# A fused attention and feed-forward block on eight cores: another order of the first loads, of the last steps of odd heads, and of the feed-forward pieces

## The chip, the cores and the metric

The kernel runs on the 8 cores of one Trainium2 chip, which form two dies of four. Each core takes one batch entry and a quarter of its query rows; nothing is exchanged between the cores while the kernel runs. The metric is the device time of the slowest core in microseconds. Engines: PE is TensorE (PEld its weight loads), DVE is VectorE, ACT is ScalarE, POOL is GpSimd, SP is SyncE, which here only issues DMAs.

## The reference

A block of attention and a gated feed-forward part, each with a layer norm ahead of it and one behind, in float32:

```python
x = x + _layernorm(attn(_layernorm(x), W_Q, W_K, W_V, W_O))   # x: (2, 1024, 512), 16 heads of 128, causal
x = x + _layernorm(ffn(_layernorm(x), w1, w3, w2))            # 512 -> 1365 -> 512
```

In `attn`, q, k and v are products of the normed tokens with one weight matrix per head, the scores are scaled by 1/sqrt(128) and masked above the diagonal, softmax weighs v, and each head's result is multiplied by its own output matrix and added up. In `ffn`, each weight matrix is replaced by its ternary form (round(w / s) clipped to -1..1, times s, where s is the mean of |w| over the whole matrix), and the result is silu(x w1) * (x w3) w2.

## The kernel before, in words

**Numbers.** Float32 values are split into a high part (rounded to the fast matmul type, by ACT) and a low part (value minus high part, by DVE or POOL), and a product is three matmuls: high x high, high x low, low x high (`TERMS`). So every operand of PE passes through two engines first, a `_hi` step on ACT and a `_lo` step on DVE or POOL.

**Order.** Every engine has its program written out by hand. A core holds 1,024 tokens as 8 tiles of 128 x 512 (`xin`), two tiles of queries (256 rows), and 16 heads; two heads make a pair, which shares one load of V weights. The lists `steps` (PE), `vector_steps` (DVE) and `scalar_steps` (ACT and POOL) give the order per head, with these names: S scores, T transposing the probabilities, K and Q the next head's keys (two halves) and queries, V the next pair's values, Z weighing values (first four of eight key tiles), Y weighing the raw tokens with both heads' probabilities for the last four key tiles, W the V weights on Y, O the output matrix. An even head ends with Z and the first V step; an odd head ends with Y(0), Y(1), Z, Y(2), Y(3), the second V step, W of the even head, W of the odd head, and four O steps. Semaphores count finished steps in these orders (`USE`, `FREED`, `SPLIT`).

**Banks.** V, Q, the first keys half and one O step take two accumulator banks in turn (`RING`, `take_turn`, which waits until DVE has emptied the bank). The second keys half uses `score[2]`, Z and W use `accum[2]` (even heads) and `score[1]` (odd heads).

**The start.** SP (lines 419 to 428) issues x tiles 0 and 1, the V weights of pair 0 (512 KB), x tiles 2 to 5, keys and queries weights of head 0, x tiles 6 and 7, the mask, and then what has to wait for a buffer. DVE computes the statistics of each tile (L688, L691), POOL the reciprocal deviation (L467, L470) and, for tiles 2 to 7, a shift (L476). DVE norms tiles 0 and 1 itself (L695), ACT norms tiles 2 to 7 (L557). PE transposes each tile (L937) into one of five banks, ACT and DVE empty it (L562, L700). Of V's first weights ACT makes the high part in two halves (L592), DVE the low part of the first half (L774), POOL that of the second (L502). PE's order is: two transposes, a group of 12 V matmuls (L984) and a transpose four times, the first keys half (L954), two transposes, the second keys half, queries (L966). Then the heads begin with S (L1004).

**A head.** After S, DVE takes the row maxima (L799, L803, L807), ACT the exponentials with their sums (L624), PE transposes them (L1015), ACT and DVE split them (L630, L813). K, Q and V results are split by ACT (L583) and DVE (L710, L707); Y and W sums by ACT (L639, L634) and two DVE operations each (L765, L767). O is added into `acc` by DVE (L858).

**Feed-forward pieces.** The ternary forms are prepared by DVE while the heads run: 33 sums of |w| (`abs_sum`, L744, one tensor_reduce over 128 x 512 each) in heads 1 to 6, then 22 cuts (`ternary`, two operations, L754 and L756) in heads 7 to 13. `ROOM` says behind which step of a head DVE takes how many sums and how many cuts; the DVE program runs them in order, between the attention's operations:

```python
ABS_COUNT = {1: 6, 2: 8, 3: 8, 5: 6, 6: 5}
CUT_FROM, CUT_TO = 7, 14
ROOM = {("S", 2): (1, 1), ("K", 1): (2, 1), ("V", 0): (5, 1), ("Y", 3): (2, 2), ("V", 1): (3, 1)}
```

Here ("V", 0) is an even head's V step, ("V", 1) and ("Y", 3) are steps of odd heads, ("S", 2) and ("K", 1) of all. After the heads the feed-forward part itself runs on PE (L1167, L1181, L1193).

Of the kernel before, what the change touches and what calls it, by code (L numbers as in the profile page):

```python
# [50 lines left out]
EARLY = (("V", 0, 0), ("V", 0, 1), ("K", 0, 0), ("K", 0, 1), ("Q", 0, 0))  # L51
# [30 lines left out]
def vector_steps(h):  # L82
# [15 lines left out]
    return order + mean + [*y, ("V", h // 2 + 1, 1), ("W", h - 1, 0), ("W", h, 0), ("O", h - 1, 0), ("O", h - 1, 1),  # L98
# [3 lines left out]
def scalar_steps(h):  # L102
# [15 lines left out]
    order += [*y, ("V", h // 2 + 1, 1), ("W", h - 1, 0), ("W", h, 0)]  # L118
# [20 lines left out]
RING = [op for op in PE_ORDER if op[0] in ("Q", "V") or op[0] == "K" and op[2] == 0  # L139
# [3 lines left out]
ROOM = {("S", 2): (1, 1), ("K", 1): (2, 1), ("V", 0): (5, 1), ("Y", 3): (2, 2), ("V", 1): (3, 1)}  # L143
# [12 lines left out]
def ternary_pieces(h):  # L156

    n, heads = h - CUT_FROM, CUT_TO - CUT_FROM
    return list(range(n * CUTS // heads, (n + 1) * CUTS // heads)) if 0 <= n < heads else []


def block_kernel(nc, x, xq, mask_in, wkqo, wv, w1, w3, w2, out):
    ctx = ExitStack()
    with ctx:
# [105 lines left out]
        s_kq_in, s_kq_hi, s_kq = sem("s_kq_in"), sem("s_kq_hi"), sem("s_kq")  # L270
        s_o_in, s_o_hi, s_o = sem("s_o_in"), sem("s_o_hi"), sem("s_o")
        s_v_in, s_v_hi, s_v = sem("s_v_in"), sem("s_v_hi"), sem("s_v")

        s_v0_hi, s_v0 = sem("s_v0_hi"), [sem(f"s_v0_{n}") for n in range(2)]
# [17 lines left out]
        def bank(op):  # L292
# [3 lines left out]
            if kind == "K":  # L296
                return score[2]
# [38 lines left out]
        def result_places(op):  # L336
# [7 lines left out]
            return qt[:, 0, :], qt[:, 1, :], bank(op)[:, 0:ROWS]  # L344

# [42 lines left out]
        def _(sp):  # L388
# [3 lines left out]
            def load_kq(n):  # L392

                if n:
                    sp.wait_ge(s_kq, n)
                sp.dma_start(raw_kqo[:, 0:2 * D], wkqo[n, :, 0:2 * D]).then_inc(s_kq_in, 16)
# [58 lines left out]
        def _(pool):  # L455
# [23 lines left out]
            def kq_lo(n):  # L479
                pool.wait_ge(s_kq_hi, n + 1)  # L480
                nc.gpsimd.tensor_tensor(w_kqo[:, n % 2, 1, 0:2 * D], raw_kqo[:, 0:2 * D], f32(w_kqo[:, n % 2, 0, 0:2 * D]),  # L481
# [17 lines left out]
            for n in range(2):  # L499
                x_rstd_of(n, 1)  # L500
            pool.wait_ge(s_v0_hi, 2)
            nc.gpsimd.tensor_tensor(w_v[:, 0, 1, v_half(1)], raw_v[:, v_half(1)], f32(w_v[:, 0, 0, v_half(1)]), ALU.subtract  # L502
                                    ).then_inc(s_v0[1], 1)
            for n in range(2, 4):
                x_rstd_of(n, 1)
                x_shift_of(n)
            for n in range(4, KT, 2):
                x_rstd_of(n, 2)
                x_shift_of(n)
                x_shift_of(n + 1)  # L510
                if n == 4:
                    kq_lo(0)
            v_lo(1)
            kq_lo(1)
# [38 lines left out]
        def _(act):  # L553
            def x_norm(n):

                act.wait_ge(s_xshift, n - 1)
# [8 lines left out]
            def kq_hi(n):  # L565
                act.wait_ge(s_kq_in, 16 * (n + 1))
                nc.scalar.activation(w_kqo[:, n % 2, 0, 0:2 * D], raw_kqo[:, 0:2 * D], ACT.Copy).then_inc(s_kq_hi, 1)  # L567
# [8 lines left out]
            def v_hi(pair):  # L576
                act.wait_ge(s_v_in, 16 * (pair + 1))
# [12 lines left out]
            act.wait_ge(s_v_in, 16)  # L590
            for half in range(2):
                nc.scalar.activation(w_v[:, 0, 0, v_half(half)], raw_v[:, v_half(half)], ACT.Copy).then_inc(s_v0_hi, 1)  # L592
            x_hi(0)
            x_hi(1)
            x_norm(2)
            x_hi(2)
            x_norm(3)
            kq_hi(0)
            x_hi(3)
            x_norm(4)  # L600
            result_hi(("V", 0, 0))
            x_norm(5)
            x_hi(4)
            x_norm(6)
            result_hi(("V", 0, 1))
            x_hi(5)
            x_norm(7)
            x_hi(6)
            result_hi(("K", 0, 0))
            x_hi(7)  # L610
            v_hi(1)
            kq_hi(1)
            result_hi(("K", 0, 1))
            result_hi(("Q", 0, 0))
# [68 lines left out]
        def _(dve):  # L683
# [13 lines left out]

            def x_lo(n):
# [60 lines left out]
            def split_sums(hi, lo, main, cross, free):  # L759
# [13 lines left out]
            dve.wait_ge(s_v0_hi, 1)  # L773
            nc.vector.tensor_tensor(w_v[:, 0, 1, v_half(0)], raw_v[:, v_half(0)], f32(w_v[:, 0, 0, v_half(0)]), ALU.subtract  # L774
                                    ).then_inc(s_v0[0], 1)
# [9 lines left out]
            x_lo(4)  # L785
            result_lo(("V", 0, 1))
            for n in range(5, KT):
                x_lo(n)
            for op in EARLY[2:]:
                result_lo(op)  # L790
            dve.wait_ge(s_mask, 16)

            for h in range(HEADS):
                sums, cuts = ABS_COUNT.get(h, 0), ternary_pieces(h)
                for op in vector_steps(h):
# [68 lines left out]
                    n_sums, n_cuts = ROOM.get((op[0], op[2]), (0, 0))  # L864
                    if h == MEANS and op[0] in ("S", "K"):
                        n_cuts = 0
# [58 lines left out]
        def _(pe):  # L925
            pe.wait_ge(s_const, 2)

            def x_transpose(n):
                if n < 2:
                    pe.wait_ge(s_xn0, n + 1)  # L930
                else:
                    pe.wait_ge(s_xn, n - 1)
# [15 lines left out]
            def keys(op):  # L948
                head, half = op[1], op[2]
                if half == 0:  # L950
# [158 lines left out]
            for n in range(2, 6):  # L1109
                values(("V", 0, n // 2 - 1), [n % 2])  # L1110
                x_transpose(n)
            pe.wait_ge(s_kq, 1)
            keys(("K", 0, 0))
            for n in range(6, KT):
                x_transpose(n)
            pe.wait_ge(s_xlo, KT)
            keys(("K", 0, 1))
            queries(("Q", 0, 0))

            for h in range(HEADS):  # L1120
                for op in steps(h):
# [7 lines left out]
                    elif op[0] == "Q":  # L1129
                        queries(op)  # L1130
                    elif op[0] == "V":
# [131 lines left out]
```

## Time and profile before

| | us |
|---|---|
| median of 2 runs | 389.21 (388.24 to 390.18) |
| the profiled execution, its own time | 389.7 |
| its span on the slowest core (core 1) | 387.9 |
| spans of the eight cores | 383.2 to 387.9 |
| PE busy | 361.9 |
| DVE, ACT, POOL busy | 257.7, 164.0, 95.3 |

The span runs from a core's first to its last instruction; the own time also holds what lies around it. The views of the trace that are used: the timeline of one engine (start, duration, engine, line, operation, output and inputs; in brackets the idle time just before and the instruction that ended it), the chain of waits that ended last (followed back from the last instruction to what released each step, printed in order of time), groups of instructions by line, and stretches of time with each engine's busy time and the granted clock of PE (1.00 is 2.4 GHz, 0.50 is 1.2 GHz). Rows are of core 1 where nothing else is said.

### The profile page before, as it was taken

What the parts mean: (1) busy time and instruction counts of PE and PEld (TensorE: products, weight loads), DVE (VectorE), ACT (ScalarE), POOL (GpSimd) and SP (SyncE); (2) the same over time, 40 slices, a digit from 0 to 9 for tenths busy, and PEclk for the clock granted to TensorE, in tenths of its full rate; (3) what the DMA queues carried; (4) which work ended last, traced back from release to release, by engine and by line L of the source; (5) the groups of instructions that cost most, each with busy time, mean ns of one, the idle gap of its engine ahead of it and who ended that gap; (6) DMA issues with size and microseconds to landing.
All of it is one profiled execution on the core that took longest, in us unless ns stands there. A gap on an engine that the chain in (4) does not pass through costs nothing.

```text
span 387.9 us, 5527 instructions; the slowest of 8 cores (383.2 to 387.9 us)
## 1 busy us (share of the span) xinstructions
PE 361.9 (93%) x2142; PEld 317.2 (82%) x2142; DVE 257.7 (66%) x537; ACT 164.0 (42%) x335; POOL 95.3 (25%) x84
## 2 busy tenths in 40 slices
PE   5889999998989999998999999999999998889994
PEld 5867989896878888887889898989897987668883
DVE  4553456866676467756785778577857865767875
ACT  3573662362535263526343625362436234431420
POOL 3632632230321231223023302330233002102001
PEclk9689989999999999999999999999999999989998
DMA  8625965111209220121112011211021104400001
GB/s 209 197 83 154 294 221 202 39 46 52 81 18 331 88 69 12 56 83 38 44 56 82 29 54 56 81 29 54 2 82 31 51 2 138 187 2 1 2 0 54
DMA packets 8362, 32.08 MB, mean 83 GB/s; under 512 B 912, under 2 KB 912, under 8 KB 7696
## 3 DMA queue, kind: packets, MB, share of 16 engines
q1 hardware_dynamic: 8336, 31.72, 26.0%
q8 instruction: 17, 0.28, 0.3%
q14 instruction: 9, 0.07, 0.1%
HBM read 31.20 MB, written 0.52 MB: 82 GB/s over the span
## 4 chain that ended last, share of the span: by engine, by line
PE 76%; DVE 14%; ACT 5%; DMA 2%; issue 1%; POOL 0%; SPq 0%; POOLq 0%; DVEq 0%
PE accum L984 12%; PE score L954 11%; PE accum L954 8%; PE tp L1059 6%; PE accum L966 6%; PE score L1004 5%; PE score L1167 4%; PE tp L1015 3%; PE accum L1091 3%; PE tp L1091 3%; PE tp L1061 3%; PE score L1015 2%; DVE small L744 2%; PE accum L1193 2%; PE accum L1038 2%; DVE values L710 2%
## 5 line engine op out<-in xcount | busy, mean ns | idle before, releaser
L624 ACT ACTIVATE probs<-score,small 128x512 f32<-128x512 f32 x48 | 32.8, 686 | 64.7 <-DVE small L799 49.2
L486 POOL TENSOR_TENSOR w_kqo<-raw_kqo,w_kqo 128x512 fp32r<-128x512 f32 x16 | 20.8, 1301 | 146.0 <-ACT w_kqo L571 146.0
L984 PE MATMUL accum<-w_v,tokens 128*128 128x256 f32 x384 | 52.8, 296 | 3.0 <-DVE tokens L700 3.0
L984 PEld LDWEIGHTS accum<-w_v,tokens 128*128 128x128 f32 x384 | 49.8, 202 | 3.2 <-DVE tokens L700 3.2
L954 PE MATMUL score<-tokens,w_kqo 128*128 128x512 f32 x192 | 48.7, 404 | 1.9 <-DVE tokens L700 1.9
L954 PE MATMUL accum<-tokens,w_kqo 128*128 128x512 f32 x192 | 46.7, 393 | 0.0
L954 PEld LDWEIGHTS score<-tokens,w_kqo 128*128 128x128 f32 x192 | 36.4, 196 | 9.4 <-DVE tokens L700 2.1
L954 PEld LDWEIGHTS accum<-tokens,w_kqo 128*128 128x128 f32 x192 | 36.3, 190 | 7.5
L481 POOL TENSOR_TENSOR w_kqo<-raw_kqo,w_kqo 128x1024 fp32r<-128x1024 f32 x16 | 38.3, 2395 | 10.2 <-ACT w_kqo L567 10.2
L813 DVE TENSOR_TENSOR pt_low<-tp,pt_low 128x512 fp32r<-128x512 f32 x32 | 22.1, 692 | 27.5 <-ACT pt_low L630 25.4
L1004 PE MATMUL score<-keys,qt 128*128 128x512 f32 x144 | 36.5, 396 | 1.1 <-DVE qt L707 0.9
L496 POOL TENSOR_TENSOR w_v<-raw_v,w_v 128x1024 fp32r<-128x1024 f32 x7 | 16.8, 2400 | 72.1 <-ACT w_v L578 72.1
L1059 PE MATMUL tp<-by_rows 128*128 128x512 f32 (+1 forms) x116 | 32.5, 345 | 1.6 <-DVE by_rows L813 1.0
L1004 PEld LDWEIGHTS score<-keys,qt 128*128 128x128 f32 x144 | 26.5, 190 | 6.8 <-DVE qt L707 1.1
L710 DVE TENSOR_TENSOR keys<-score,keys 128x512 fp32r<-128x512 f32 x16 | 11.1, 692 | 29.1 <-ACT keys L583 29.1
L710 DVE TENSOR_TENSOR values<-accum,values 128x512 fp32r<-128x512 f32 x16 | 11.0, 690 | 25.6 <-ACT values L583 25.6
L966 PE MATMUL accum<-tokens,w_kqo 128*128 128x256 f32 x192 | 26.9, 289 | 0.0
L1061 PE MATMUL tp<-by_rows 128*128 128x256 f32 (+1 forms) x116 | 26.8, 250 | 0.0
L583 ACT ACTIVATE values<-accum 128x512 fp32r<-128x512 f32 x16 | 9.5, 596 | 40.8 <-PE accum L984 40.8
L1059 PEld LDWEIGHTS tp<-by_rows 128*128 128x128 f32 x116 | 21.8, 188 | 4.5 <-DVE y_rows L767 1.3
L639 ACT ACTIVATE y_rows<-tp 128x256 fp32r<-128x256 f32 x29 | 11.2, 385 | 31.4 <-PE tp L1061 31.4
L966 PEld LDWEIGHTS accum<-tokens,w_kqo 128*128 128x128 f32 x192 | 24.1, 190 | 0.1
(140 smaller groups left out, 724.6 us busy)
## 6 DMA issues: line engine op xcount, KB each, us to landing
ternary_f<-w SPq DMA_DIRECT2D x3, 2816.0 KB, 12.2
raw_kqo<-wkqo SPq DMA_DIRECT2D x16, 512.0 KB, 3.6
raw_v<-wv SPq DMA_DIRECT2D x8, 512.0 KB, 4.9
raw_kqo<-wkqo SPq DMA_DIRECT2D x16, 256.0 KB, 2.6
ternary_f<-x SPq DMA_DIRECT2D x8, 256.0 KB, 7.8
tokens_f<-w SPq DMA_DIRECT2D x1, 1536.0 KB, 8.2
tokens_f<-w SPq DMA_DIRECT2D x1, 1280.0 KB, 11.0
raw_v<-xq SPq DMA_DIRECT2D x1, 512.0 KB, 4.4
```

Of the source, the lines that this page charges most:

```text
L481: nc.gpsimd.tensor_tensor(w_kqo[:, n % 2, 1, 0:2 * D], raw_kqo[:, 0:2 * D], f32(w_kqo[:, n % 2, 0, 0:2 * D]), ALU.subtract).then_inc(s_kq, 1)
L486: nc.gpsimd.tensor_tensor(w_kqo[:, n % 2, 1, 2 * D:3 * D], raw_kqo[:, 2 * D:3 * D], f32(w_kqo[:, n % 2, 0, 2 * D:3 * D]), ALU.subtract).th ...
L624: nc.scalar.activation(probs[:, half_of(n)], score[n][:, :], ACT.Exp, bias=negmax[:, t:t + 1], scale=-1.0 if half == t else 1.0, accum_out ...
L710: nc.vector.tensor_tensor(lo, src, f32(hi), ALU.subtract).then_inc(s_acc_free, 1)
L813: nc.vector.tensor_tensor(lo, t_bank(op[2]), f32(hi), ALU.subtract).then_inc(s_t_free, 1)
L954: ins = nc.tensor.matmul(bank(op)[:, :], w_kqo[:, head % 2, a, c * E:(c + 1) * E], xnt[:, b, c, half_of(half)], start=(c == 0 and n == 0), ...
L966: ins = nc.tensor.matmul(dst, w_kqo[:, head % 2, a, D + c * E:D + (c + 1) * E], own[:, b, c, :, 0:OWN], start=(c == 0 and n == 0), stop=(c ...
L984: ins = nc.tensor.matmul(bank(op)[:, k * 2 * E:(k + 1) * 2 * E], xnt[:, a, c, q_tile(2 * part + k)], w_v[:, pair % 2, b, c * 2 * E:(c + 1) ...
L1004: ins = nc.tensor.matmul(score[tile + half][:, :], qt[:, a, q_tile(tile)], kt[:, b, half_of(half)], start=(n == 0), stop=(n == 2))
L1059: nc.tensor.matmul(sums[:, :, first:P], x_rows[:, 0, j, q_tile(c)], p[:, :, first:P], start=(j == 0), stop=False)
L1061: ins = nc.tensor.matmul(sums[:, 0:2, first:P], x_rows[:, 1, j, q_tile(c)], p[:, 0:2, first:P], start=False, stop=(j == HK - 1))
L1091: ins = nc.tensor.matmul(bank(op)[:, :], zt[:, h % 2, a, q_tile(t)], w_kqo[:, (h + 1) % 2, b, 2 * D:3 * D], start=(n == 0), stop=(n == 2))
```

## The change

The order of the loads: x tiles 0 to 3, the V weights in two halves, x tiles 4 and 5, the keys half of head 0's weights, x tiles 6 and 7, the queries half, the mask, head 1's weights (into `probs`, which is free until the first exponentials), then those with a wait; `w3` ahead of head 2's weights. DVE norms tiles 0 to 3, 6 and 7, ACT norms 4 and 5, and the shift is computed for these two alone; DVE makes the low parts of both V halves and of head 0's keys weights, POOL that of its queries weights. PE's order at the start becomes four transposes, the four V groups, four transposes, the first keys half, queries, the second keys half. The first keys half of head 0 leaves the ring of banks for `accum[2]`. In odd heads the second V step of PE is cut in two halves with W of the even head between them; on ACT and DVE the V step stands behind that W. The feed-forward pieces get other counts per head and other places.

```diff
-EARLY = (("V", 0, 0), ("V", 0, 1), ("K", 0, 0), ("K", 0, 1), ("Q", 0, 0))
+EARLY = (("V", 0, 0), ("V", 0, 1), ("K", 0, 0), ("Q", 0, 0), ("K", 0, 1))
+VECTOR_NORMS, SCALAR_NORMS = (0, 1, 2, 3, 6, 7), (4, 5)
...
-ABS_COUNT = {1: 6, 2: 8, 3: 8, 5: 6, 6: 5}
+ABS_COUNT = {1: 6, 2: 8, 3: 8, 5: 5, 6: 6}
-CUT_FROM, CUT_TO = 7, 14
+CUT_COUNT = {8: 5, 9: 2, 10: 5, 11: 3, 12: 5, 13: 2}
...
 (steps, PE)
-    return ahead + mean + [y[0], y[1], ("Z", h, 0), y[2], y[3], ("V", pair + 1, 1), ("W", h - 1, 0), ("W", h, 0),
+    return ahead + mean + [y[0], y[1], ("Z", h, 0), y[2], y[3], ("half V", pair + 1, 1), ("W", h - 1, 0), ("V", pair + 1, 1),
+                           ("W", h, 0),
 (vector_steps, and scalar_steps alike)
-    return order + mean + [*y, ("V", h // 2 + 1, 1), ("W", h - 1, 0), ("W", h, 0), ("O", h - 1, 0), ("O", h - 1, 1),
+    return order + mean + [*y, ("W", h - 1, 0), ("V", h // 2 + 1, 1), ("W", h, 0), ("O", h - 1, 0), ("O", h - 1, 1),
...
-ROOM = {("S", 2): (1, 1), ("K", 1): (2, 1), ("V", 0): (5, 1), ("Y", 3): (2, 2), ("V", 1): (3, 1)}
+ROOM = ({("S", 2): (4, 2), ("K", 1): (4, 3)},
+        {("S", 2): (4, 2), ("Q", 0): (2, 0), ("Y", 3): (2, 1)})
...
+        def raw_kq(n):
+            return probs[:, 0:2 * D] if n == 1 else raw_kqo[:, 0:2 * D]
...
 (SP)
+                if n == 2:
+                    sp.wait_ge(s_k0, 1)
+                    sp.wait_ge(s_kq, 1)
...
-            for n in range(2):
+            for n in range(4):
                 load_x(n)
-            load_v(0)
-            for n in range(2, 6):
+            for half in range(2):
+                load_first_v(half)
+            for n in range(4, 6):
                 load_x(n)
-            load_kq(0)
+            load_first_kq(0)
             for n in range(6, KT):
                 load_x(n)
+            load_first_kq(1)
             sp.dma_start(mask[:, :], mask_in).then_inc(s_mask, 16)
+            load_kq(1)
             load_v(1)
-            load_kq(1)
             load_o(1)
+            sp.dma_start(raw_tern[:, MC:2 * MC, :], w3).then_inc(s_w_in[1], 16)
             load_kq(2)
             load_v(2)
-            sp.dma_start(raw_tern[:, MC:2 * MC, :], w3).then_inc(s_w_in[1], 16)
...
 (ACT, head 0)
+                        if h == 0:
+                            act.wait_ge(s_kq, 2)
...
 (DVE)
-            x_statistics(0, 1)
-            x_statistics(1, 1)
+            x_statistics(0, 2)
+            x_statistics(2, 1)
             early_norm(0)
             early_norm(1)
...
-            x_statistics(2, 1)
+            x_statistics(3, 1)
             x_lo(0)
-            x_statistics(3, 1)
             x_lo(1)
+            early_norm(2)
+            early_norm(3)
+            first_v_lo(0)
+            first_v_lo(1)
+            x_lo(2)
             x_statistics(4, 2)
-            x_lo(2)
             x_lo(3)
-            x_statistics(6, 2)
+            x_statistics(6, 1)
+            x_statistics(7, 1)
+            early_norm(6)
+            early_norm(7)
+            first_k_lo()
+            for n in range(4, KT):
+                x_lo(n)
...
 (PE)
-            for n in range(2, 6):
-                values(("V", 0, n // 2 - 1), [n % 2])
+            x_transpose(2)
+            x_transpose(3)
+            values(("V", 0, 0))
+            values(("V", 0, 1))
+            for n in range(4, KT):
                 x_transpose(n)
+            pe.wait_ge(s_k0, 1)
+            keys(("K", 0, 0))
             pe.wait_ge(s_kq, 1)
-            keys(("K", 0, 0))
-            for n in range(6, KT):
-                x_transpose(n)
             pe.wait_ge(s_xlo, KT)
+            queries(("Q", 0, 0))
             keys(("K", 0, 1))
-            queries(("Q", 0, 0))
```

## Rows read from the trace of the kernel before

**Rows 1.** The page's head, and its part 1: busy time of each engine.
```profile
span 387.9 us, 5527 instructions; the slowest of 8 cores (383.2 to 387.9 us)
...
PE 361.9 (93%) x2142; PEld 317.2 (82%) x2142; DVE 257.7 (66%) x537; ACT 164.0 (42%) x335; POOL 95.3 (25%) x84
```
**Rows 2.** Timeline of PE, the first 36 us.
```profile
10.68 2.93 PE L984 MATMUL accum<-w_v,tokens 128*128 128x256 f32 x12 [3.01 <-DVE tokens L700]
...
26.89 4.61 PE L954 MATMUL score<-tokens,w_kqo 128*128 128x512 f32 x12 [1.89 <-DVE tokens L700]
...
33.85 2.34 PE L1004 MATMUL score<-keys,qt 128*128 128x512 f32 x9 [0.93 <-DVE qt L707]
```
**Rows 3.** Timeline of PE on core 4, the same stretch: the first score matmuls.
```profile
31.04 2.33 PE L1004 MATMUL score<-keys,qt 128*128 128x512 f32 x9 [0.93 <-DVE qt L707]
```
**Rows 4.** Stretch 12 to 13 us: busy time by engine, granted clock, DMA share, GB/s.
```profile
12.00:13.00 1.00, 1.00 (x7) 1.00 (x7) 1.00 (x3) 0.35 (x1) 0.73 (x2) 0.50 1.08 358
```
**Rows 5.** The chain of waits in order of time: start, duration, engine and line.
```profile
74.79 2.04 PE score L1004 x9
...
90.53 2.97 DVE small L744 x5
...
117.33 2.04 PE score L1004 x9
...
147.76 2.97 PE accum L984 x24
...
156.08 2.04 PE score L1004 x9
...
228.09 2.96 PE accum L984 x24
232.85 1.67 PE tp L1091 x6
234.51 1.37 PE accum L1091 x6
235.88 2.04 PE score L1004 x9
...
313.87 2.04 PE score L1004 x9
```
**Rows 6.** Timeline of DVE, heads 2, 8 and 9.
```profile
77.61 0.76 DVE L807 CUSTOM_DVE_ANT_0 score<-score,mask,small 128x512 f32<-128x512 f32 x1
...
80.66 0.69 DVE L813 TENSOR_TENSOR pt_low<-tp,pt_low 128x512 fp32r<-128x512 f32 x1 [1.69 <-ACT pt_low L630]
...
207.83 0.69 DVE L710 TENSOR_TENSOR keys<-score,keys 128x512 fp32r<-128x512 f32 x1 [1.46 <-ACT keys L583]
...
211.92 0.69 DVE L710 TENSOR_TENSOR values<-accum,values 128x512 fp32r<-128x512 f32 x1 [2.21 <-ACT values L583]
...
229.00 0.42 DVE L767 TENSOR_TENSOR y_rows<-tp,rest 128x256 fp32r<-128x256 f32 x1
```
**Rows 7.** DVE's groups by line, 60 to 330 us: busy us, mean ns, idle before.
```profile
L756 DVE SCALAR_TENSOR_TENSOR ternary<-ternary_f,small,is_less 128x512 fp32r<-128x512 f32 x22 | 16.5, 752 | 0.8
...
L754 DVE TENSOR_SCALAR is_less<-ternary_f,small 128x512 f32<-128x512 f32 x22 | 10.5, 479 | 0.0
```
**Rows 8.** Timeline of ACT, the first V weights.
```profile
7.81 1.15 ACT L592 ACTIVATE w_v<-raw_v 128x512 fp32r<-128x512 f32 x2 [5.80 <-DMA raw_v<-wv]
```
**Rows 9.** DVE's groups by line, 0 to 34 us.
```profile
L688 DVE BATCH_NORM_STATS2 small<-ternary_f 128x6 f32<-128x512 f32 x8 | 5.3, 681 | 3.5 <-DMA ternary_f<-x 3.5
...
L700 DVE TENSOR_TENSOR tokens<-tp,tokens 128x512 fp32r<-128x512 f32 x4 | 2.7, 672 | 0.7 <-ACT tokens L562 0.7
...
L695 DVE TENSOR_SCALAR ternary_f<-ternary_f,small 128x512 f32<-128x512 f32 x2 | 1.1, 546 | 0.7 <-POOL small L470 0.7
```
**Rows 10.** Two longer stretches: busy time by engine, granted clock, DMA share, GB/s.
```profile
46.00:58.00 12.00, 12.00 (x70) 10.94 (x69) 5.43 (x12) 6.93 (x16) 5.94 (x5) 0.81 0.69 224
200.00:300.00 100.00, 98.84 (x609) 87.00 (x608) 70.57 (x149) 47.57 (x100) 25.70 (x14) 1.00 0.16 47
```

More of the change, by code:

```diff
@@ L117, in scalar_steps @@
         return order + ([("nat", 0, n) for n in range(HK)] if h == 0 else []) + [("V", h // 2 + 1, 0)]
-    order += [*y, ("V", h // 2 + 1, 1), ("W", h - 1, 0), ("W", h, 0)]
+    order += [*y, ("W", h - 1, 0), ("V", h // 2 + 1, 1), ("W", h, 0)]
     return order + ([("v", (h + 3) // 2, 0)] if (h + 3) // 2 < PAIRS else [])
@@ L156, in ternary_pieces @@
 def ternary_pieces(h):
-    n, heads = h - CUT_FROM, CUT_TO - CUT_FROM
-    return list(range(n * CUTS // heads, (n + 1) * CUTS // heads)) if 0 <= n < heads else []
+    before = sum(CUT_COUNT[k] for k in CUT_COUNT if k < h)
+    return list(range(before, before + CUT_COUNT.get(h, 0)))
 def block_kernel(nc, x, xq, mask_in, wkqo, wv, w1, w3, w2, out):
@@ L269, in block_kernel @@
         s_xt, s_xhi, s_xlo = sem("s_xt"), sem("s_xhi"), sem("s_xlo")
-        s_kq_in, s_kq_hi, s_kq = sem("s_kq_in"), sem("s_kq_hi"), sem("s_kq")
+        s_kq_in, s_kq_hi, s_kq, s_k0 = sem("s_kq_in"), sem("s_kq_hi"), sem("s_kq"), sem("s_k0")
+        s_kq1_in = sem("s_kq1_in")
+        s_kq0_in, s_kq0_hi = [sem(f"s_kq0_in{n}") for n in range(2)], sem("s_kq0_hi")
         s_o_in, s_o_hi, s_o = sem("s_o_in"), sem("s_o_hi"), sem("s_o")
         s_v_in, s_v_hi, s_v = sem("s_v_in"), sem("s_v_hi"), sem("s_v")
+        s_v0_in = [sem(f"s_v0_in{n}") for n in range(2)]
         s_v0_hi, s_v0 = sem("s_v0_hi"), [sem(f"s_v0_{n}") for n in range(2)]
@@ L296, in bank @@
             if kind == "K":
-                return score[2]
+                return score[2] if part else accum[2]
             if kind == "M":
@@ L497, in v_lo @@
                                         ).then_inc(s_v, 1)
[L499 to L512, printed above, removed]
+            for n, count in VARIANCES:
+                x_rstd_of(n, count)
+                for k in range(n, n + count):
+                    if k in SCALAR_NORMS:
+                        x_shift_of(k)
+            first_q_lo()
+            kq_lo(1)
             v_lo(1)
-            kq_lo(1)
             for h in range(HEADS):
@@ L576, in v_hi @@
             def v_hi(pair):
-                act.wait_ge(s_v_in, 16 * (pair + 1))
+                act.wait_ge(s_v_in, 16 * pair)
                 nc.scalar.activation(w_v[:, pair % 2, 0, :], raw_v[:, :], ACT.Copy).then_inc(s_v_hi, 1)
@@ L588, in x1_hi, with first_v_hi, first_kq_hi @@
                                      ).then_inc(s_x1hi, 1)
-            act.wait_ge(s_v_in, 16)
-            for half in range(2):
+            def first_v_hi(half):
+                act.wait_ge(s_v0_in[half], 16)
                 nc.scalar.activation(w_v[:, 0, 0, v_half(half)], raw_v[:, v_half(half)], ACT.Copy).then_inc(s_v0_hi, 1)
+            def first_kq_hi(half):
+                act.wait_ge(s_kq0_in[half], 16)
+                nc.scalar.activation(w_kqo[:, 0, 0, half_of(half)], raw_kqo[:, half_of(half)], ACT.Copy
+                                     ).then_inc(s_kq0_hi, 1)
             x_hi(0)
             x_hi(1)
-            x_norm(2)
+            first_v_hi(0)
+            first_v_hi(1)
             x_hi(2)
-            x_norm(3)
-            kq_hi(0)
             x_hi(3)
             x_norm(4)
+            x_norm(5)
+            first_kq_hi(0)
+            x_hi(4)
+            x_hi(5)
+            first_kq_hi(1)
+            x_hi(6)
+            x_hi(7)
             result_hi(("V", 0, 0))
-            x_norm(5)
-            x_hi(4)
-            x_norm(6)
             result_hi(("V", 0, 1))
-            x_hi(5)
-            x_norm(7)
-            x_hi(6)
+            kq_hi(1)
             result_hi(("K", 0, 0))
-            x_hi(7)
             v_hi(1)
-            kq_hi(1)
+            result_hi(("Q", 0, 0))
             result_hi(("K", 0, 1))
-            result_hi(("Q", 0, 0))
             for h in range(HEADS):
@@ L863, in _ @@
                             statistics(0, t, acc[:, t, :])
-                    n_sums, n_cuts = ROOM.get((op[0], op[2]), (0, 0))
-                    if h == MEANS and op[0] in ("S", "K"):
-                        n_cuts = 0
+                    n_sums, n_cuts = ROOM[h % 2].get((op[0], op[2]), (0, 0))
                     for _ in range(min(sums, n_sums)):
@@ L949, in keys @@
                 head, half = op[1], op[2]
-                if half == 0:
+                if op in RING:
                     take_turn(op)
@@ L1130, in _ @@
                         queries(op)
+                    elif op[0] == "half V":
+                        pe.wait_ge(s_v, op[1])
+                        values(("V", *op[1:]), [0])
+                    elif op[0] == "V" and op[2]:
+                        values(op, [1])
                     elif op[0] == "V":
```

50 lines of the change are left out of this document (31 added, 19 removed).

## The prediction

> **What bounds the kernel now.** First the page's engine line: PE is busy for 361.9 of 387.9 us, DVE for 66%, ACT and POOL for less than half [rows 1]. So the time is PE's work plus 26 us in which PE waits, plus whatever PE does slowly. The reader is to ask of every edit whether it shortens a PE wait or a slow PE stretch; work of the other engines costs only where PE waits for it.
>
> Next the PE timeline of the start [rows 2]. The first matmul of the values V stands at 10.68 us after an idle time of 3.01; its 12 matmuls take 2.93 us. The second half of head 0's keys stands at 26.89 after 1.89 of idle and takes 4.61; the first score matmul S(0) is at 33.85 after 0.93. On core 4 the same S(0) stands at 31.04 [rows 3], so the start differs by 2.8 us between cores, and the slowest core sets the time. PE is also slow in two stretches: at 12 to 13 us the granted clock is 0.50, that is 1.2 of 2.4 GHz [rows 4], behind the 3.01 pause; the keys half of 4.61 behind the 1.89 pause is slow too, since at V's full rate (24 matmuls of 256 columns in 2.96 [rows 5]) its 12 of 512 would take about 2.9.
>
> Then the chain of waits for the heads [rows 5], read as a ruler: the first score matmuls of heads 2, 4, 6, 10 and 14 stand at 74.79, 117.33, 156.08, 235.88 and 313.87. A pair of heads takes 42.54, 38.75, then 39.9 and 39.0 on average. PE does the same matmuls in each pair, so the differences are waits. In the long pair the chain leaves PE for DVE: five absolute sums (L744) from 90.53, 2.97 us or 0.594 each, placed between the values of head 2 and the reductions of head 3's scores. The shortest pair, heads 4 and 5, has no feed-forward piece at that place, but has pieces in its odd tail.
>
> **Part by part: the odd tails.** I take the tail from the first V matmul of an odd head to the next head's first score. In head 5 it takes 156.08 - 147.76 = 8.32 us, in head 9 235.88 - 228.09 = 7.79 [rows 5]. Its PE work is V 2.96, two W steps together 232.85 - 228.09 - 2.96 = 1.80, and four O steps. The first pair of O takes 1.67 and the second 1.37 for equally many matmuls; the 0.30 is a wait of O on the low half of W(h-1), which DVE makes only after V's and, in heads 1, 3, 5 and 7, after one to three feed-forward pieces. The change puts W(h-1) between V's halves and takes the pieces after V away (ROOM has no entry for V). Then a half V (1.48) covers the evacuation of W(h-1), and the first O pair (1.37) that of W(h). New tail: 1.48 + 0.90 + 1.48 + 0.90 + 2.74 = 7.50, so 0.82 is gained in head 5 (the same in head 1, which has the same pieces) and 0.29 in head 9.
>
> What the move could cost: W(h-1) waits for the low half of Y(3), and all of PE's queue (V's second half, W(h), O) stands behind it. Cover is now 1.48 instead of 2.96. That low half starts at 229.00 and takes 0.42, so it is ready at 229.42 [rows 6]; the half V ends at 228.09 + 1.48 = 229.57. It holds by 0.15. If DVE is later by x, each of seven tails costs x - 0.15. The single V entry on ACT and DVE moves behind W(h-1); the bank's next user comes a head later.
>
> **Pieces at other places.** Sums and ternary cuts leave the step after the even heads' V (heads 2, 6, 8, 10, 12) and go behind S(2) (up to four sums or two cuts), the even heads' second keys half (four or three) and the odd heads' Q (two sums). What they save is the part of the pair periods above a clean pair. A clean pair is heads 4 and 5 with the new tail: 38.75 - 0.82 = 37.93. Six pairs from 74.79 to 313.87 take 239.08 now, 227.58 clean: 11.5 us. Head 1's tail adds 0.8.
>
> Do the new places hold them? A sum costs 0.594 [rows 5]; a cut is a compare of 0.48 and a select of 0.75 [rows 7], 1.2 together. Behind S(2) DVE has from 77.61 + 0.76 = 78.37 to 80.66, when the first transposed probabilities need it: 2.29 us [rows 6]; four sums take 2.38, two cuts 2.4. That is late by 0.1. Behind an even head's second keys half it has from 207.83 + 0.69 = 208.52 to 211.92, 3.4 us [rows 6]; four sums 2.38 fit, three cuts (3.6) are late by 0.2. Behind the late piece stand V's low half and the next head's score reductions, then exp on ACT, then the transposes on PE; the first keys half of the next head (2.9) covers that chain, so 0.1 to 0.2 should not reach PE. I keep 0.5 back for the steps that don't fit exactly: 11.5 + 0.8 - 0.5 = 11.8 us. Bounds: nothing, if all pauses only move, and 12.3.
>
> **The start.** x tiles 2 and 3 now come ahead of the V weights, which land in two halves. The first V matmul needs the low halves of tokens 0 and 1 and of the weights. Now: weights of V land at 7.81 (ACT's wait ends there) [rows 8]; as many bytes (two tiles and V, then four tiles) stand in the queue ahead of that point afterwards, so x tile 3 lands at about 7.8 and, at the 358 GB/s of [rows 4], V's halves about 0.75 and 1.5 later, near 9.3. DVE now does all of this itself and in order: four statistics (0.68 each), four norms (0.55), tokens 0 and 1 and both weight halves (0.67 to 0.69) [rows 9]. From the first statistics at 3.5 that is 3.5 + 4 x (0.68 + 0.55 + 0.68) = 11.1 without a wait; with the four short aggregates and the wait for tile 2 I put V at 12.0, an estimate, 1.3 later than now. The price of the norms that ACT lost is in this sum.
>
> From 10.68 to 26.89 - 1.89 = 25.0 PE now works without a pause [rows 2]: four V groups, six transposes, the first keys half, 14.3 us. Afterwards the same stretch starts at 12.0 and has two transposes less (they fall before V; 1,024 columns at V's slow rate of 3,072 in 2.93 are 1.0). It ends at 25.3. Now queries stand next, ahead of the second keys half, and they need what is ready: ACT and DVE have the last token tile (and POOL the queries' weights) while the first keys half runs. Queries took 33.85 - 0.93 - 31.5 = 1.4, the keys half 2.9 at full rate. S(0) at 25.3 + 1.4 + 2.9 = 29.6: the pauses of 1.89 and 0.93 and the slow keys half go. S(0) also needs the low half of Q, which DVE now makes under the keys half. Gain on the slowest core 33.85 - 29.6 = 4.25; on core 4 only 1.4. Bounds: S(0) at 27.5, if PE is at full rate early (I count two of the four V groups as slow, 2 x (2.93 - 1.48) = 2.9, of which the wait for the norms of tokens 6 and 7 takes some back); 35.5, if all 48 V matmuls and the first keys half run at half rate (3.0 + 2.9 more).
>
> Costed at nothing: the w3 load now runs ahead of kq(2) and v(2) on SP's queue; it has no wait, its first reader is DVE's sum in head 1, and kq(2) is read by ACT only behind head 0's first transposes. SP waits for both V halves before v(1), with w3 behind; by the sum above that wait ends near 12. kq(1) lands in probs, so head 0's exp, with all of ACT's head 0 behind it, waits for POOL's second weight split: POOL's small steps end with the last statistics, long before; its cover is queries and the second keys half (4.3 us), and if POOL came a whole cover late, so would exp: a loss between 0 and 4.3, taken as 0. The first keys half in accum2 and the shifted ring parity add no wait.
>
> **Sum.** 389.7 (the profiled execution; its span is 387.9, so 1.8 lie around it) - 4.25 - 11.8 = 373.65. The profiled execution is 0.5 above the median of 389.21, so 373.1; I say 373. What a measurement tells from no change is about 2%, 7.8 us.
>
> **Rivals.** (B) The start gains nothing: DVE's longer list delays V, and PE stays at half rate into the keys. For it: 12.0 is later than 10.68, and there are two pauses around the first transposes. Against: PE has no later pause. Time 389.2 - 11.8 = 377.4, up to 379.1 if S(0) is at 35.5. (C) The pieces only move: in each of the 11 heads that have pieces PE is late by 0.8, as the windows are filled to the last tenth. Price 9 of 11.8: about 382. For it: 2.38 against 2.29. Against: what follows at once is needed by PE only microseconds later. (D) No change, 388 to 389: C in full and B. (E) Slower: PE, once it pauses less, is granted less clock. From 46 to 58 us the granted clock is 0.81 with DMA busy at 0.69 [rows 10]. The first pair shows its price: from 33.85 to 74.79 is 40.94, against 37.93 + 0.82 = 38.75, so 2.2 us for a stretch of 12 or a little more, at most 0.18 per us. It decides when the stretch becomes about 16/0.18 = 89 us longer; held from S(0) to head 14 (some 276 us) it costs up to 50 and ends near 423. Against: from 200 to 300 PE is busy for 98.84 of 100 us at a granted clock of 1.00 [rows 10], so pauseless PE work alone does not bring it.
> The Trainium skill, page "TensorE: Matmul & The Clock Gate", Part 1 (the note on the peak-current limiter), says that once three cores of a die run dense matmuls the die goes to 13/16 of its clock for as long as the load lasts. The 0.81 of [rows 10] is that figure, but the 1.00 of the next row, with all eight cores in their heads, speaks against the rule's "as long as"; by the rule E would be the forecast.
>
> **How the numbers follow.** Forecast 70%, its own range 368.5 to 377; B 13%, C 9%, D 4%, E 4%. Faster by over 2% (under 381.4): 70 + 13 + half of C = 88%; within 2%: the other half of C and D, 8%; slower 4%. The range goes from S(0) at 27.5 with core 1's extra (its rest after S(0) is 1.8 longer than core 4's, 383.2 - 31.04 against 387.9 - 33.85) gone, 368.5, up to most of B and a part of C, 381.
>
> **What would show it.** Right: V near 12, no PE pause between the V group and S(0), the second keys half in about 2.8, S(0) near 29.6; pairs of heads at 37.9 to 38.1; the two O pairs both near 1.37; no L744 or L756 in the chain before head 15. Wrong: a pause ahead of W(h-1) on DVE's y_rows; ACT's exp or PE's transposes late behind pieces; 0.50 beyond 20 us or 0.81 after 65 us.

## The result and the profile after

The changed kernel takes 372.97 us (median of 11 executions), the kernel before in the same session 389.84 (10). The ratio of the means, 373.5 to 389.8, is 0.9584 with an interval of 0.9546 to 0.9622: 4.2% faster, where the prediction said 373.0 against 389.2. Ratios, and the times below, leave out disturbed executions, in which some cores show a lower granted clock (one of the kernel before at 407.99; one of the kernel with the pieces alone at 419.53, with 0.81 to 0.82 on four cores); in one set of experiments the kernel before had no other, so that set is read against the changed kernel run beside it. The profiled execution of the changed kernel took 372.41, its span is 370.6 on core 3; rows are of that core where nothing else is said.

The page's head, its engine line and the first line of its part 4 (shares of the chain that ended last), changed kernel:

```profile
span 370.6 us, 5530 instructions; the slowest of 8 cores (368.1 to 370.6 us)
...
PE 353.4 (95%) x2142; PEld 315.8 (85%) x2142; DVE 261.8 (71%) x543; ACT 161.9 (44%) x332; POOL 93.6 (25%) x83
...
PE 87%; DVE 5%; ACT 2%; DMA 2%; issue 1%; POOL 0%; SPq 0%; POOLq 0%; DVEq 0%
```

Against [rows 1] the same 2,142 matmuls stand in a span that is 17.3 shorter. PE is busy for 8.5 us less and idle for 8.8 less. The 8.5 are not all faster work: from S(2) to S(14) PE is busy for 231.73 us before and 229.01 now, although the granted clock averages 1.00 there before and the one slow stretch among the heads (below) lies there now. The busy time also holds short waits, such as the 0.30 in the first O pair's 1.67. DVE does 4 us more than before, and yet its share of the chain is 5%, where it was 14%.

Timeline of PE: the start, and the one pause among the heads.

```profile
8.04 1.91 PE L980 MATMUL tp<-identity,ternary_f 128*128 128x128 f32 x8 [2.71 <-DVE ternary_f L726]
11.82 1.97 PE L980 MATMUL score<-identity,ternary_f 128*128 128x128 f32 x8 [1.87 <-DVE ternary_f L726]
13.44 6.68 PE L1027 MATMUL accum<-w_v,tokens 128*128 128x256 f32 x48
...
24.75 1.68 PE L1009 MATMUL accum<-tokens,w_kqo 128*128 128x256 f32 x12
26.26 2.93 PE L997 MATMUL score<-tokens,w_kqo 128*128 128x512 f32 x12
29.03 2.54 PE L1047 MATMUL score<-keys,qt 128*128 128x512 f32 x9
...
171.05 0.51 PE L1102 MATMUL tp<-by_rows 128*128 128x512 f32 x1 [0.39 <-DVE small L888]
```

The first six rows answer to [rows 2]. From 13.44 on no row has a bracket until 171.05: V's 48 matmuls follow each other, the second keys half has its full rate (2.93 instead of 4.61), and S(0) stands at 29.03 instead of 33.85. On the eight cores S(0) stood at 31.04 to 33.85, and now at 28.70 to 30.03.

Timeline of DVE: the start, the odd tail of head 3, and head 7.

```profile
6.64 0.69 DVE L719 BATCH_NORM_STATS2 small<-ternary_f 128x6 f32<-128x512 f32 x1 [1.43 <-DMA ternary_f<-x]
...
7.47 0.97 DVE L726 TENSOR_SCALAR ternary_f<-ternary_f,small 128x512 f32<-128x512 f32 x2
...
10.62 0.69 DVE L741 TENSOR_TENSOR tokens<-tp,tokens 128x512 fp32r<-128x512 f32 x1 [0.16 <-ACT tokens L585]
11.23 0.99 DVE L726 TENSOR_SCALAR ternary_f<-ternary_f,small 128x512 f32<-128x512 f32 x2
12.14 1.28 DVE L731 TENSOR_TENSOR w_v<-raw_v,w_v 128x512 fp32r<-128x512 f32 x2
...
98.35 0.42 DVE L808 TENSOR_TENSOR y_rows<-tp,rest 128x256 fp32r<-128x256 f32 x1
...
170.10 0.69 DVE L751 TENSOR_TENSOR keys<-score,keys 128x512 fp32r<-128x512 f32 x1 [1.40 <-ACT keys L606]
...
170.84 0.15 DVE L888 TENSOR_SCALAR small<-tp 128x3 f32<-128x3 f32 x1
```

The chain of waits, answering to [rows 5]: the first score matmuls of heads 2 to 14, and one odd tail (head 3).

```profile
67.35 2.04 PE score L1047 x9
...
97.43 1.51 PE accum L1027 x12
...
99.96 1.49 PE accum L1027 x12
...
102.32 1.44 PE tp L1134 x6
103.77 1.36 PE accum L1134 x6
105.13 2.04 PE score L1047 x9
...
144.85 2.04 PE score L1047 x9
...
183.42 2.04 PE score L1047 x9
...
221.20 2.04 PE score L1047 x9
...
296.75 2.04 PE score L1047 x9
```

No sum and no cut (before: L744 x5) is left in it between S(0) and head 14. Heads 2 and 3 take 105.13 - 67.35 = 37.78, each pair of heads 8 to 13 37.77 to 37.78, but heads 4 and 5 take 39.72 and heads 6 and 7 38.57. Three stretches (busy time by engine, granted clock, DMA share, GB/s) explain the first of the two:

```profile
107.00:123.00 16.00, 16.00 (x89) 14.52 (x88) 6.79 (x15) 6.87 (x15) 3.67 (x2) 0.82 0.45 143
123.00:138.00 15.00, 15.00 (x98) 13.64 (x97) 11.37 (x26) 8.17 (x18) 3.70 (x2) 1.00 0.18 52
200.00:300.00 100.00, 100.00 (x632) 90.43 (x631) 76.58 (x159) 45.60 (x97) 23.29 (x12) 1.00 0.15 45
```

At 107 to 123 the granted clock is 0.82; the stretch of [rows 10] at 46 to 58 is not there, so in this trace it stands elsewhere rather than being gone. From 200 to 300 PE is busy for 100.00 of 100 us, at 1.00.

Where the 17.3 come from, place by place: S(0) 33.85 - 29.03 = 4.82. S(0) to S(2) 40.94 - 38.32 = 2.62 (some 2.2 of it the clock of 0.81, which stood in that pair before). S(2) to S(14) 239.08 - 229.40 = 9.68, in which the clock of 0.82 now costs 1.94 (39.72 - 37.78). The rest, 74.03 and 73.85, 0.18.

### The profile page after: what moved, and what is told of

Read it like the earlier page. It is cut to its first block, busy times and chain, and to the rows that moved or that the text cites. A ratio compares the mean times of both kernels' runs of the same rounds, so it can differ in the third digit from the quotient of the medians.

```text
span 370.6 us, 5530 instructions; the slowest of 8 cores (368.1 to 370.6 us)
## 1 busy us (share of the span) xinstructions
PE 353.4 (95%) x2142; PEld 315.8 (85%) x2142; DVE 261.8 (71%) x543; ACT 161.9 (44%) x332; POOL 93.6 (25%) x83
## 4 chain that ended last, share of the span: by engine, by line
PE 87%; DVE 5%; ACT 2%; DMA 2%; issue 1%; POOL 0%; SPq 0%; POOLq 0%; DVEq 0%
PE accum L1027 13%; PE score L997 11%; PE accum L997 11%; PE score L1047 8%; PE accum L1009 6%; PE tp L1102 5%; PE score L1217 4%; PE tp L1058 4%; PE accum L1134 3%; PE tp L1134 3%; PE tp L1104 3%; PE accum L1115 2%; PE accum L1243 2%; PE accum L1081 2%; PE score L1058 2%; PE score L1081 2%
## 5 line engine op out<-in xcount | busy, mean ns | idle before, releaser
L1027 PE MATMUL accum<-w_v,tokens 128*128 128x256 f32 x384 | 51.8, 290 | 0.0
L1027 PEld LDWEIGHTS accum<-w_v,tokens 128*128 128x128 f32 x384 | 48.4, 196 | 0.0
L997 PE MATMUL score<-tokens,w_kqo 128*128 128x512 f32 x192 | 46.8, 393 | 0.0
L997 PEld LDWEIGHTS score<-tokens,w_kqo 128*128 128x128 f32 x192 | 35.3, 190 | 6.6
L507 POOL TENSOR_TENSOR w_kqo<-raw_kqo,w_kqo 128x1024 fp32r<-128x1024 f32 x14 | 33.5, 2396 | 8.8 <-ACT w_kqo L590 8.8
```

Source lines behind the costliest of these rows:

```text
L507: nc.gpsimd.tensor_tensor(w_kqo[:, n % 2, 1, 0:2 * D], raw_kq(n), f32(w_kqo[:, n % 2, 0, 0:2 * D]), ALU.subtract).then_inc(s_kq, 1)
L997: ins = nc.tensor.matmul(bank(op)[:, :], w_kqo[:, head % 2, a, c * E:(c + 1) * E], xnt[:, b, c, half_of(half)], start=(c == 0 and n == 0), ...
L1027: ins = nc.tensor.matmul(bank(op)[:, k * 2 * E:(k + 1) * 2 * E], xnt[:, a, c, q_tile(2 * part + k)], w_v[:, pair % 2, b, c * 2 * E:(c + 1) ...
```

## The experiments

**Is the order of the tail worth anything?** V whole, ahead of both W:

```diff
-    ..., ("half V", pair + 1, 1), ("W", h - 1, 0), ("V", pair + 1, 1), ("W", h, 0), ...
+    ..., ("half V", pair + 1, 1), ("V", pair + 1, 1), ("W", h - 1, 0), ("W", h, 0), ...
```

> The changed kernel with one part undone: in the odd heads both halves of V stand ahead of W of the even head again, on PE, ACT and DVE; the pieces and the start stay changed. Theory (the O steps wait 0.28 to 0.30 us per odd head for the low half of W, and the order of the steps takes that away): the tails of seven odd heads get 0.1 to 0.3 longer each, from 7.70 measured in the changed kernel to 7.8 to 8.0; total +0.7 to +2.0 us over the 373.0 of the changed kernel, and the first O pair back at 1.67. Rival 1 (the order is the larger half of the gain in the tails, the pieces the smaller): +4 us or more. Rival 2 (with the pieces out of the way the order is worth nothing): within 0.4 us.

It took 371.32, ratio 0.9582 (0.9539 to 0.9624), the same as the changed kernel's 0.9584. The chain in head 3 of this kernel:

```profile
98.90 2.96 PE accum L1027 x24
...
103.66 1.66 PE tp L1134 x6
105.32 1.36 PE accum L1134 x6
106.68 2.04 PE score L1047 x9
```

The first O pair waits again (1.66 against 1.44), as the prediction read it in [rows 5], but the tail is 106.68 - 98.90 = 7.78, against 105.13 - 97.43 = 7.70 with the new order. The new order gains 0.22 at O and gives most of it back ahead of it: its two W steps take 1.02 (98.94 to 99.96 in the chain above) and 0.87, together 1.89, where they take 103.66 - 98.90 - 2.96 = 1.80 here, and V's halves 3.00 instead of 2.96. A pair is 37.87 instead of 37.78, some 0.6 us in all seven tails, a little less than the 0.7 to 2.0 expected; the times do not tell it from nothing.

**Do the pieces cost by where they stand?** The changed kernel with the counts and places of before:

```diff
-ROOM = ({("S", 2): (4, 2), ("K", 1): (4, 3)},
-        {("S", 2): (4, 2), ("Q", 0): (2, 0), ("Y", 3): (2, 1)})
+ROOM = ({("S", 2): (1, 1), ("K", 1): (2, 1), ("V", 0): (5, 1), ("Y", 3): (2, 2), ("V", 1): (3, 1)},) * 2
```

> The changed kernel with the counts and places of the feed-forward pieces undone (also behind V, as before); order of the tail and the start stay changed. Theory (pieces behind V stand in the chain that leads to the next head's exponentials, and behind the second V step they delay the low half of W): heads 3, 7, 9, 11, 13 lose 2.6, 1.0, 0.8, 0.8, 0.8 again between the even head's V and the queries (6.0 together), the tails of heads 1, 3, 5, 7 some 0.2 to 1.3 each (2 to 3 together), and 0.3 per odd head that has sums behind its second keys half: 381 to 383. Rival (the new order of the tail and the earlier start give enough slack to hide them): 373 to 375.

It took 382.39, ratio 0.9866 (0.9822 to 0.9910): 2.8% of 387.4, or 11, are lost again. Its chain on core 5, heads 2 and 3:

```profile
68.08 2.07 PE score L1048 x9
...
83.09 0.69 DVE values L750
83.78 2.97 DVE small L784 x5
86.75 0.61 DVE score L843
...
107.09 0.69 DVE values L750
107.78 1.78 DVE small L784 x3
...
111.60 2.05 PE score L1048 x9
```

The chain leaves PE for DVE behind V, at both places where the old list put sums. This pair takes 43.52, the next four 38.47, 40.57, 38.95 and 38.91, all above 37.78. On cores 1 and 5 the pair holds a second cost: behind PE's pauses the granted clock is 0.50 from 91 to 93 us (core 5). On the six other cores the pair takes 42.13 to 42.20. The kernel before shows the same: 42.50 to 42.56 on three cores, and 43.80 to 43.99 on the five whose granted clock falls in that pair. The prediction did not count this. Here the order of the tail does count: the tail of head 1 is 8.02 instead of 8.32, that of head 3 9.20 instead of 9.51, but that of head 9, with no piece behind V, 7.70.

**What is the start worth?** Two kernels have the start of before, one with the new pieces and the new tail, one with the new pieces alone.

> The kernel before with the new heads (order of the tail, counts and places of the pieces) and its own start. Theory (the start is worth 4.6 us where a core falls to the half clock a second time, some 2 on the others, and the slowest of eight cores sets the time): 375.0 to 378.0, with the first score matmul between 31 and 34 us on the eight cores and 9.5 to 12 us less than the kernel before. Rival (the start's gain is not independent: what is saved early is waited for later): 373 to 374, as the changed kernel.

> The kernel before with the counts and places of the feed-forward pieces of the changed kernel, and nothing else of it. Theory (the pieces are nearly all of the gain in the heads; the order of the tail is worth 0.1 per odd head without pieces behind V): pairs of heads at 37.9, 10.5 to 12 us less than the kernel before. Rival (the tails gain by the order, as I had predicted 0.29 of each without pieces: 2 us): pairs at 38.2 to 38.4, 8 to 9.5 us less.

The first took 376.5 (373.8 to 377.06), ratio 0.972 (0.9677 to 0.9763): 1.4% or 5.3 above the changed kernel's ratio, with S(0) at 31.05 to 33.87. The second took 374.22, 374.47 and 375.62, 3.0 (by the middle one) above the changed kernel beside it (371.52, below), with S(0) at 31.15 to 33.87 and pairs of 37.87, the one with head 7 of 38.66; of the 3.0 some 0.6 is the tail's old order, by the first experiment. In both traces heads 12 and 13 take 0.5 more than a clean pair, on all cores: one small DVE operation (a TENSOR_TENSOR on 128x1) takes 2.37 us there, where it takes 0.15 elsewhere. What holds it stays open, and that 0.5 isn't shown to come from the start. So the start is worth some 4.8 by the first and 1.9 by the second, and the pieces alone bring a clean pair without any change of the tail's order. What they save against the kernel before, 10.5 to 12 by the expectation, this set can't show.

**V started 1.4 later than predicted (1.8 where the chain has it, at 13.79): does that matter?** DVE's list puts the statistics of tile 2, which wait for its load, ahead of the norms of tiles 0 and 1. Here these norms come first:

```diff
             x_statistics(0, 2)
-            x_statistics(2, 1)
             early_norm(0)
             early_norm(1)
+            x_statistics(2, 1)
```

> The changed kernel with one move: DVE takes the statistics of token tile 2, for which it waits on its DMA until 6.64 us, behind the norms of tiles 0 and 1 and not ahead of them. Theory (DVE's list in order, with the wait for tile 2 at its head, sets the start of V, which came 1.8 us later than I had put it): norm of tile 0 at 6.1 instead of 7.5, the first transposes near 6.7, V near 12.7 instead of 13.8, and the first score matmul 0.5 to 1.0 earlier: 372.0 to 372.5. Rival (V's matmuls then run longer at the half clock, which ends near 15 us either way): V near 12.7, but the first score matmul within 0.3 of the changed kernel's, 372.7 to 373.2.

370.72, ratio 0.9566 (0.9531 to 0.9601). The timeline of PE on core 4 of this kernel:

```profile
6.95 2.13 PE L980 MATMUL tp<-identity,ternary_f 128*128 128x128 f32 x8 [1.19 <-DVE ternary_f L726]
...
12.82 7.90 PE L1027 MATMUL accum<-w_v,tokens 128*128 128x256 f32 x48
...
29.65 1.52 PE L1047 MATMUL score<-keys,qt 128*128 128x512 f32 x6
```

In the changed kernel V stands on this core at 13.17 and takes 7.15: here it starts 0.35 earlier and ends 0.40 later. S(0) is on average over the cores at 29.06, where it was at 29.14 (29.19 and 29.83 in the two later traces of the changed kernel), and neither it nor the time can be told from no change. But this move brought V forward by only 0.28 on average, 13.06 to 12.78, so it doesn't settle what an earlier V is worth. The 56 cores of the seven traces with the new start, this one among them, say more. S(0) stands 8.87 to 8.94 behind V's end on every one. The eight earliest V (11.88 to 12.43) have S(0) at 28.13 to 29.18, the eight latest (13.79 to 14.40) at 29.20 to 31.14. V's length, 6.49 to 7.97, follows its start only weakly: in the changed kernel core 1 starts first (12.16) and takes 7.85, core 7 starts last (13.54) and takes 7.57. So V at 12.0 would probably have brought S(0) forward as well; no run tests that on all cores.

**Is it PE's pauses that keep the clock low?** The same, with twelve warm-up matmuls instead of nine and eight more on the ones, whose results nobody reads, between the second and the third transpose. They add work to PE, and the computation is whole.

```diff
+            for _ in range(8):
+                nc.tensor.matmul(accum[0][:, 0:P], identity[:, :], ones[:, :], start=True, stop=True)
             x_transpose(2)
```

The changed kernel as it is ran beside it.

> The changed kernel itself, timed beside the next three, and against the kernel before on the same chip. All theories: the ratio of 0.958 again, with a first score matmul between 28.5 and 30.5 us on the eight cores and pairs of heads at 37.8.

> The changed kernel with the statistics of tile 2 behind the first two norms, and with PE kept busy by matmuls that nobody reads: 12 instead of 9 ahead of the first transpose, and 8 between the second and the third transpose. Theory (V ran 0.6 to 2.2 us longer than at full rate since PE had paused twice before it and the granted clock was 0.50 until about 15 us): no 0.50, transposes at 0.6 each, V's 48 matmuls in 5.7 to 5.9 us; the next bound is then the norm of token tile 7 on DVE, which ends near 20.5, so the first score matmul comes only 0.3 to 0.9 earlier than in the kernel with the norms first: 0.3 to 0.9 us less. Rival 1 (the pause is not what brings the clock down): V still takes 6.3 to 7.9 and the added matmuls delay it by 0.5 or more: 0 to 1 us more. Rival 2 (the V stretch hides behind the norms anyway): V in 5.8, time unchanged within 0.2.

The changed kernel took 371.52; S(0) on average at 29.19. The bridged kernel took 369.68 and 369.75, with S(0) at 27.56 to 28.26. To give it an interval both ran again:

> The changed kernel as it is, on the chip of the next run. All theories: 370.5 to 373, 4.2 (3.8 to 4.6)% under the kernel before where that runs undisturbed; S(0) at 28.2 to 30.2 on the eight cores. If the stretch with the granted clock at 0.81 belongs to the chip and not to the order of the work, it is either missing here or stands at a place other than 107 to 123 us.

> The kernel of e7 again (the third tile's statistics behind the first two norms, 12 warm-up matmuls, 8 matmuls on ones between the second and the third transpose), to give it an interval. Theory (the low clock at the start follows PE's pauses ahead of the third transpose, and 48 matmuls of V at 1.00 take 6.0 us): S(0) at 27.5 to 28.3 and 1.0 to 2.0 less than the changed kernel beside it, 369.2 to 370.8. Rival (e7's two undisturbed runs were lucky, what S(0) gains is given back by the second half of the keys, which would wait for its weights): within 0.5 of the changed kernel.

371.35, ratio 0.9574 (0.9545 to 0.9603), and 369.12, ratio 0.9519 (0.9493 to 0.9544): 2.2 less than the changed kernel, a little more than expected, and the fastest version of this study. S(0) stood at 28.96 to 31.14 without the bridge (three cores above the 30.2 expected) and at 27.47 to 28.13 with it. The stretch from 8 to 20 us on core 2 (its S(0) at 31.14 is the latest without the bridge), first of the changed kernel in this set, then of the bridged one:

```profile
8.00:20.00 12.00, 9.20 (x47) 8.80 (x48) 9.80 (x22) 5.03 (x9) 4.70 (x12) 0.57 0.99 301
```

```profile
8.00:20.00 12.00, 10.89 (x91) 10.17 (x88) 10.09 (x24) 6.86 (x13) 5.37 (x14) 1.00 1.03 322
```

And the bridged kernel's timeline of PE (core 3):

```profile
8.63 1.95 PE L1152 MATMUL accum<-ones,identity 128*128 128x128 f32 x16
11.37 1.11 PE L980 MATMUL score<-identity,ternary_f 128*128 128x128 f32 x8 [0.79 <-DVE ternary_f L726]
12.52 5.99 PE L1027 MATMUL accum<-w_v,tokens 128*128 128x256 f32 x48
...
20.09 0.66 PE L980 MATMUL score<-identity,ternary_f 128*128 128x128 f32 x4 [0.28 <-DVE ternary_f L726]
...
28.05 2.54 PE L1047 MATMUL score<-keys,qt 128*128 128x512 f32 x9
```

The pause ahead of the third transpose is 0.79 instead of 1.87, the transposes take 1.11 instead of 1.97, V 5.99 instead of 6.68 (compared with core 3 of the first trace). On all eight cores of both bridged traces V takes 5.99 or 6.00, against 6.49 to 7.97 above. Some 0.6 is given back: S(0) stands 9.5 behind V's end instead of 8.9, as the last transpose waits for DVE's norm, 0.28 by its row and the restart with it. So the low clock at the start follows PE's own pauses. Which of the two additions does it, the longer warm-up or the eight matmuls, isn't told apart. The Trainium skill, page "TensorE: Matmul & The Clock Gate", Part 1, says the same: the low clock is the default, and activity releases it.

**Why is a clean pair 0.15 shorter than predicted?** From Q of an odd head to the second V step took 9.96 in head 5 before and takes 9.65 now. The theory: before, two pieces stood behind the odd heads' second keys half on DVE and delayed Y's low parts. Two sums put back there:

```diff
-        {("S", 2): (4, 2), ("Q", 0): (2, 0), ("Y", 3): (2, 1)})
+        {("S", 2): (4, 2), ("K", 1): (2, 0), ("Y", 3): (2, 1)})
```

> The changed kernel with the two sums of odd heads 1 and 3 (and one of head 5) behind the second keys half, where they stood before, instead of behind Q. Theory (there they stand ahead of the low half of Y(0), and Y(2) waits for that bank; taking them away is the 0.3 us per pair that the clean pair of 37.78 is below my 37.93 with 0.2 more in the tail): from the queries to the second V step 9.9 to 10.0 in heads 1 and 3 against 9.65 in heads 9 to 13; total +0.5 to +0.9. Rival (it makes no difference, the 0.3 comes from elsewhere): 9.65 in all.

It took 370.35 in its one execution, 1.2 below the changed kernel beside it (371.52), where 0.5 to 0.9 more was expected: one execution doesn't decide that, and the reading goes by the trace. The chain in head 3:

```profile
89.34 1.42 PE accum L1009 x12
...
99.23 1.51 PE accum L1027 x12
```

From Q to V it is 9.89 in head 3 and 9.95 in head 1, 0.24 and 0.30 longer, as the theory says. In head 5, where only one sum comes, it is 9.66, and from head 9 on, with no sum, 9.65. So two sums there cost 0.24 to 0.30, and one costs nothing.

## Why the prediction was right, and where it was not

**PE sets the time, pieces and start are the two terms: right.** Pieces put back cost 11 (predicted 11.8 with the tails), the start of before some 1.9 to 4.8 (predicted 4.25). That the sum came out to the tenth is luck: the errors below, on both sides, cancel.

**The start: right at its end, with two steps wrong that cancelled by luck.** V was put at 12.0 from DVE's list alone. It starts at 13.44 here and at 12.16 to 13.54 on the eight cores, as PE's order puts four transposes ahead of it, and DVE's list is cut by waits for the other engines: for tile 2 until 6.64, then for PE's two slow transposes (0.95 a tile) and ACT, so that the norms of tiles 2 and 3 start only at 11.23 and PE's second transposes at 11.82. On the other side two V groups were counted at the low clock, 2 x 2.93 + 2 x 1.48 = 8.8, and V took 6.7 (6.51 to 7.85 on the eight cores). The first keys half was to end at 25.3; queries start at 24.75, and S(0) stands at 29.03, where 29.6 was said. So V started 1.4 later than said and was 2.1 shorter. Nothing shows that the two errors belong together: V's length follows its start only weakly, as the cores above show.

**W between V's halves: mis-sized.** In head 9 it was to bring 0.29 (7.79 to 7.50); it brings 0.09, as the experiment on the order shows. The cover of 0.15 for Y(3)'s low half was about 0: that half ends at 98.35 + 0.42 = 98.77, W starts at 98.83. W(h-1) then takes 1.02 instead of 0.90, and the first O pair 1.44 instead of 1.37. Where pieces stand behind V the order is worth 0.3, as the experiment with the old pieces shows, but the change takes those pieces away as well.

**A clean pair: 37.93 predicted, 37.78 measured.** The tail is 0.20 longer than predicted, and Q to V 0.3 shorter; the latter was not foreseen and comes from the two pieces that stood behind the odd heads' second keys half. Six such pairs are 0.9 less than predicted.

**Six pairs: 227.58 predicted (228.08 with the 0.5 kept back), 229.40 measured.** Six clean ones are 226.68. The stretch at the low clock adds 39.72 - 37.78 = 1.94, head 7 adds 0.79. The 1.94 is lost in the third pair as the first pair gained some 2.2: the stretch moved, and the sum had neither. Head 7 was missed: the three means of |w| stand in the bank that Y(1) needs; DVE reads them at 170.71 to 170.99, behind the keys' low part (170.10 to 170.79), and PE waits for 0.39 there. The kernel before has the same pause, in its timeline of PE:

```profile
183.31 0.50 PE L1059 MATMUL tp<-by_rows 128*128 128x512 f32 x1 [0.40 <-DVE small L843]
```

So the pieces' places do not make it, and the prediction, which counted all above a clean pair as a saving, counted it too. The means' two matmuls (169.27 to 169.41) add 0.14; the rest, 0.26, I put down to PE's start after the pause, which is argued only. The pair with head 7 takes 38.55 to 38.66 in every kernel with the new pieces that has been read for it.

**The rivals.** B, C and D fell, as S(0) came 2.8 earlier on the average of the eight cores (31.98 to 29.14) and 3.8 on the latest, and a clean pair has no late piece. E fell, though one of its signs, 0.81 after 65 us, is there: a low clock for 16 us at a cost of 1.94, or 0.12 per us, where 0.18 was the bound. The Trainium skill, page "TensorE: Matmul & The Clock Gate", Part 1 (the note on the peak-current limiter), lets 13/16 last as long as the load does; this trace shows it for 16 us and then 1.00 at the same load, so here the measurement decides against that part of the rule.

**Costed at nothing: right.** The w3 load, exp behind POOL's split, and the ring's parity show no pause of PE between V and 171.05.

## What to carry to other kernels

Work that an engine does on the side, in the order of its program, belongs behind a step that leaves it time before its next result is needed: the same 55 pieces cost 11 us at the old places, those behind V among them, and show no wait in the chain of the heads behind S, the even heads' second keys half, and the odd heads' Q and Y(3). When a start is predicted, follow the chain through all engines, as an engine's own list says only how early it could be. And where PE has to pause ahead of a long stretch, a few matmuls that nobody reads can keep that stretch at the full rate: eleven of them, with the norms put first, brought 2.2 us, where the norms put first alone can't be told from no change.

## What was not expected of the hardware

The stretch with the granted clock at 0.81 to 0.82 stood at 46 to 58 us before (core 1) and at 107 to 123 after (0.82 to 0.83 on cores 0 to 3), each time at about 2 us. The 0.93 to 0.94 that cores 4 to 7 average over 107 to 123 is no level of its own: read us by us, it is 0.81 from about 109 to 113 and 1.00 afterwards. Cores 4 and 5 also have 0.81 at 30 to 33 us and cores 6 and 7 at 56 to 58, so two neighbouring cores fall and rise together there. The two repeats of the changed kernel and the kernel with the pieces alone, which has the old order of loads, show none among the heads. So the same kernel has the stretch in one trace and not in two others: as the expectation for the last of these put it, it is missing there, and the order of the work alone does not bring it. What does stays open; it wasn't tried.

The granted clock in the records can miss a low stretch: on core 4 of the norms-first kernel it reads 1.00 throughout, and yet V's 48 matmuls took 7.90, against 5.99 on core 3 of the bridged kernel. Four or five of them start in each half us from 13.5 to 17.0, and six or seven from then on. The duration is the safer sign.
